# The end of the first stage in another order: logarithm, quotient, roots, and two operations moved into the search

### Which function is being tuned?

```
x = x + tanh(g_xattn) * wkv(time_decay, time_first, layernorm(x), ctx)     # 8 x 256 tokens of 512
x = x + tanh(g_ffn) * moe(layernorm(x))

wkv, per channel, over the 256 tokens of a sequence (k = layernorm(x), v = ctx):
    y_t = (e1 * aa + exp(u + k_t) * v_t) / (e1 * bb + exp(u + k_t))        # running maxima left out
moe: logits = x @ Wg + bg; the best 2 of 4 experts, softmax over them
    for each expert: the 512 tokens with the largest weight among those assigned to it
        y = (gelu(tok @ W1[e]) @ W2[e]) * weight, added to the rows of the tokens
```

### Which lines change?

Seven moves at the end of the first stage. (1) In the loop of ScalarE the sums of squares of tiles 11 and 12 move behind the last logarithm and root. (2) The last quotient goes from GpSimd to VectorE. (3) The three constants of VectorE are made ahead of it. (4) Statistics and moments of the last three tiles are interleaved. (5) The roots of their variances go from GpSimd's power to ScalarE's Ln and Exp. (6) The last copy of router sums stands ahead of the copy of row tile 14. (7) Two operations on `rest` go from ahead of the search into its rounds 5 and 6, and three that stood in rounds 5 to 7 go to rounds 7 to 9.

```diff
@@ -771,6 +773,14 @@
                 some = slice(part * UN // 2, (part + 1) * UN // 2)
                 nc.scalar.copy(lgt[:, some], ps[:, PL, some]).then_inc(s_ltc, 1)
 
+            def last_roots():
+
+                some = slice(EDGE2[NG - 1], TT)
+                act.wait_ge(s_mv2, TT - EDGE2[NG - 1])
+                nc.scalar.activation(var2[:, some], mv2[:, :, 1], ACT.Ln, bias=eps[:, :]).then_inc(s_lnv2, 1)
+                act.wait_ge(s_lnv2, 1)
+                nc.scalar.activation(r2_all[:, some], var2[:, some], ACT.Exp, scale=-0.5).then_inc(s_r2last, 1)
+
             def w1_half_row(j):
 
                 act.wait_ge(s_w1, START + 16)
@@ -789,14 +799,19 @@
                 if u > 0:
                     for t in rows_out(u - 1):
                         take_rows(t)
-                        sum_squares(t)
+                        if u < UNITS - 2:
+                            sum_squares(t)
+                if u == UNITS - 1:
+                    sum_squares(TT - 5)
                 if u in SUMS:
                     w1_half_row(SUMS.index(u))
...
                     router_copy(0)
             take_rows(TT - 3)
+            sum_squares(TT - 4)
+            router_copy(1)
             take_rows(TT - 2)
-            router_copy(1)
+            last_roots()
             take_rows(TT - 1)
             w1_half_row(len(SUMS))
             act.wait_ge(b_shift, 1)
@@ -921,24 +936,25 @@
             def scales2(g):
 
                 some = slice(EDGE2[g], EDGE2[g + 1])
-                if g < NG - 1:
-                    pool.wait_ge(s_sq2, EDGE2[g + 1])
-                    hold(pool, "pool")
-                    nc.gpsimd.tensor_scalar(var2[:, some], sq2[:, some], 1.0 / D, EPS, ALU.mult, ALU.add).then_inc(s_var2, 1)
-                else:
-                    pool.wait_ge(s_mv2, EDGE2[g + 1] - EDGE2[g])
-                    hold(pool, "pool")
-                    nc.gpsimd.tensor_scalar(var2[:, some], mv2[:, :, 1], EPS, None, ALU.add).then_inc(s_var2, 1)
+                pool.wait_ge(s_sq2, EDGE2[g + 1])
+                hold(pool, "pool")
+                nc.gpsimd.tensor_scalar(var2[:, some], sq2[:, some], 1.0 / D, EPS, ALU.mult, ALU.add).then_inc(s_var2, 1)
                 pool.wait_ge(s_var2, g + 1)
                 nc.gpsimd.tensor_tensor(r2_all[:, some], var2[:, some], mhalf[:, some], ALU.pow).then_inc(s_r2, 1)
-                if g == NG - 1:
-                    nc.gpsimd.tensor_scalar(neg2[:, some], mv2[:, :, 0], -1.0, None, ALU.mult).then_inc(s_neg2, 1)
+
+            def last_means():
+
+                pool.wait_ge(s_mv2, TT - EDGE2[NG - 1])
+                hold(pool, "pool")
+                nc.gpsimd.tensor_scalar(neg2[:, EDGE2[NG - 1]:TT], mv2[:, :, 0], -1.0, None, ALU.mult).then_inc(s_neg2, 1)
 
             def norm2(t):
 
-                pool.wait_ge(s_r2, max(g for g in range(NG) if EDGE2[g] <= t) + 1)
                 if t >= EDGE2[NG - 1]:
+                    pool.wait_ge(s_r2last, 1)
                     pool.wait_ge(s_neg2, EDGE2[NG - 1] + 1)
+                else:
+                    pool.wait_ge(s_r2, max(g for g in range(NG) if EDGE2[g] <= t) + 1)
                 if t >= RING:
                     g = group_of(t - RING)
                     pool.wait_ge(s_xn2st[g], 16 * len(runs(FIRST[g], FIRST[g + 1])))
@@ -949,7 +965,8 @@
             for u in range(UNITS):
                 if u in SCALES1:
                     scales1(SCALES1[u])
-                quotient(u)
+                if u < UNITS - 1:
+                    quotient(u)
                 if u in SCALES2:
                     scales2(SCALES2[u])
                 for t in ROWS_IN.get(u, ()):
@@ -959,7 +976,7 @@
             norm2(8)
             scales2(NG - 2)
             norm2(9)
-            scales2(NG - 1)
+            last_means()
             def share_top(count, m):
 
                 pool.wait_ge(c_wtop, START + count)
@@ -1133,42 +1150,65 @@
                     dve.wait_ge(setup_p, 2)
                     nc.vector.tensor_tensor(wg_c[:, :, :], wg_raw[:, :, :], wg_mean[:, :].unsqueeze(1).to_broadcast([P, CT, E]),
                                             ALU.subtract).then_inc(setup_d, 1)
-            residual(UNITS - 1)
-            for i, t in enumerate(range(EDGE2[NG - 1], TT)):
+            def last_quotient():
+
+                u = UNITS - 1
+                dve.wait_ge(s_r, u + 1)
+                dve.wait_ge(s_num, u + 1)
+                dve.wait_ge(s_x1t, u - 1)
+                some = slice(0, length(u))
+                nc.vector.tensor_tensor(y_a[:, u % 2, some], num[:, u % 2, some], rden[:, u % 2, some], ALU.mult).then_inc(s_y, 1)
+
+            def last_stats(t):
+
+                i = t - EDGE2[NG - 1]
                 if t < FIRST[NG - 1]:
                     dve.wait_ge(s_x1, t + 1)
...
                     dve.wait_ge(s_row, t + 1)
                     nc.vector.bn_stats(bn2[:, i, :], ps[:, PR[t], :]).then_inc(s_bn2, 1)
-            for i in range(TT - EDGE2[NG - 1]):
+
+            def last_moments(t):
+
+                i = t - EDGE2[NG - 1]
                 dve.wait_ge(s_bn2, i + 1)
                 nc.vector.bn_aggr(mv2[:, i, :], bn2[:, i, :]).then_inc(s_mv2, 1)
 
...
             nc.vector.memset(ones16[:, :], 1.0).then_inc(setup_d, 1)
             dve.wait_ge(s_cst, 16)
             nc.vector.tensor_copy(tri16[:, :], cst[:, C_TRI:C_TRI + P]).then_inc(setup_d, 1)
             nc.vector.tensor_copy(group16[:, :], cst[:, C_GRP:C_GRP + P]).then_inc(setup_d, 1)
+            last_quotient()
+            residual(UNITS - 1)
+            last_stats(TT - 3)
+            last_stats(TT - 2)
+            last_moments(TT - 3)
+            last_stats(TT - 1)
+            last_moments(TT - 2)
+            last_moments(TT - 1)
...
             dve.wait_ge(s_ltt, 2)
             dve.wait_ge(s_r2, 1)
             step(nc.vector.tensor_tensor(lg[:, 0:SPT, :], routed[:, 0, 0:SPT],
                                          r2_all[:, 0:SPT].unsqueeze(2).to_broadcast([P, SPT, E]), ALU.mult))
-            dve.wait_ge(s_r2, NG)
+            dve.wait_ge(s_r2, NG - 1)
+            dve.wait_ge(s_r2last, 1)
             step(nc.vector.tensor_tensor(lg[:, SPT:inner, :].rearrange("p (q b) e -> p q b e", b=CT), routed[:, 1:NG - 1],
                                          r2_all[:, SPT:inner].rearrange("p (q b) -> p q b", b=CT).unsqueeze(3)
                                          .to_broadcast([P, NG - 2, CT, E]), ALU.mult))
@@ -1253,10 +1293,14 @@
                 elif r == 4:
                     scales_of(1, 0)
                 elif r == 5:
+                    step(nc.vector.tensor_tensor(rest[:, :, :], prob_e, vals[:, :, :, 1], ALU.subtract))
+                elif r == 6:
+                    step(nc.vector.tensor_scalar(rest[:, :, :], rest[:, :, :], 2048.0, None, ALU.mult))
+                elif r == 7:
                     step(nc.vector.tensor_copy(vals[:, :, :, 2], rest[:, :, :]))
-                elif r == 6:
+                elif r == 8:
                     step(nc.vector.tensor_tensor(rest[:, :, :], rest[:, :, :], vals[:, :, :, 2], ALU.subtract))
-                elif r == 7:
+                elif r == 9:
                     step(nc.vector.tensor_scalar(vals[:, :, :, 3], rest[:, :, :], 2048.0, None, ALU.mult))
 
             def lane(r):
@@ -1265,8 +1309,6 @@
             nc.vector.tensor_copy(vals[:, :, :, 0], cst[:, C_TOK:C_TOK + TT].unsqueeze(1).to_broadcast([P, E, TT]))
             step(nc.vector.tensor_tensor(prob[:, :, :], pex[:, :, :], over_experts(psum_r[:, :]), ALU.mult))
             step(nc.vector.tensor_copy(vals[:, :, :, 1], prob_e))
-            step(nc.vector.tensor_tensor(rest[:, :, :], prob_e, vals[:, :, :, 1], ALU.subtract))
-            step(nc.vector.tensor_scalar(rest[:, :, :], rest[:, :, :], 2048.0, None, ALU.mult))
             dve.wait_ge(b_lanes, 1)
             spread = ps[:, 0, :]
             for r in range(ROUNDS):
```

More of the change, by code:

```diff
@@ L328, in program @@
         s_r2 = sem("r2_ready")
+        s_lnv2 = sem("last_logarithms_ready")
+        s_r2last = sem("last_r2_ready")
         s_xn2 = sem("xn2_ready")
@@ L1143, in _ @@
                     nc.vector.bn_stats(bn2[:, i, :], ps[:, PR[t], :]).then_inc(s_bn2, 1)
-            for i in range(TT - EDGE2[NG - 1]):
+            def last_moments(t):
+                i = t - EDGE2[NG - 1]
                 dve.wait_ge(s_bn2, i + 1)
                 nc.vector.bn_aggr(mv2[:, i, :], bn2[:, i, :]).then_inc(s_mv2, 1)
+            nc.vector.memset(ones16[:, :], 1.0).then_inc(setup_d, 1)
+            dve.wait_ge(s_cst, 16)
+            nc.vector.tensor_copy(tri16[:, :], cst[:, C_TRI:C_TRI + P]).then_inc(setup_d, 1)
+            nc.vector.tensor_copy(group16[:, :], cst[:, C_GRP:C_GRP + P]).then_inc(setup_d, 1)
+            last_quotient()
[6 more added lines that the diff above has]
+            last_moments(TT - 1)
             steps = [0]
@@ L1162, in _ @@
             inner, edge = TT - SPT, CT - SPT
[L1163 to L1166, removed]
```

### What did one profiled run look like?

One profiled execution on the slowest core, in us unless ns is written; L12 is line 12 of the kernel. 1 busy time (PEld: TensorE's weight loads), 2 busy tenths in 40 slices (PEclk: granted clock), 3 DMA queues, 4 the chain that ended last, 5 costly groups with the idle time before them and its releaser, 6 DMA issues.

```text
span 493.7 us, 7252 instructions
## 1 busy us (share of the span) xinstructions
PE 418.9 (85%) x2009; PEld 200.7 (41%) x2009; DVE 316.3 (64%) x608; ACT 252.8 (51%) x382; POOL 115.1 (23%) x128
## 2 busy tenths in 40 slices
PE   3578877710189999999999999999999999999992
PEld 2344433300044444444444444444444444444440
DVE  7989999788759993291788338278823727771000
ACT  6547688876425447671455676154469524440000
POOL 0857736751031003132000312100031210001111
PEclk9978899965589999999999999999999999999997
DMA  7893011399034406629100754800083220000311
GB/s 267 315 391 121 17 71 41 144 301 397 32 85 151 189 0 242 207 38 343 24 1 0 282 164 105 282 16 0 1 324 122 34 31 1 0 0 1 42 23 21
DMA packets 23123, 59.57 MB, mean 121 GB/s; under 512 B 1280, under 2 KB 1408, under 8 KB 21056
## 3 DMA queue, kind: packets, MB, share of 16 engines
q1 hardware_dynamic: 19008, 50.15, 27.3%
q0 software_dynamic: 3664, 8.65, 8.6%
q10 hardware_dynamic: 432, 0.54, 0.3%
HBM read 46.76 MB, written 12.58 MB: 120 GB/s over the span
## 4 chain that ended last, share of the span: by engine, by line
PE 70%; DVE 18%; issue 4%; ACT 4%; POOL 1%; DMA 1%; ACTq 0%; DVEq 0%; POOLq 0%
PE ps L656 34%; PE ps L671 34%; DVE arena L1045 6%; DVE arena L1064 2%; DVE bn L1030 2%; DVE arena L1278 2%; DVE arena L1075 1%; PE ps L619 1%; DMA arena<-xn_table,idx 1%; ACT rows L747 1%; ACT arena L763 1%; DVE arena L1060 1%; ACT arena L766 1%; POOL arena L976 0%; DVE arena L1333 0%
## 5 line engine op out<-in xcount | busy, mean ns | idle before, releaser
L656 PE MATMUL ps<-arena,early 128*128 128x512 f16 x768 | 166.4, 379 | 1.3 <-ACT arena L839 1.3
L671 PE MATMUL ps<-arena 128*128 128x512 f16 x768 | 167.4, 379 | 0.0
L656 PEld LDWEIGHTS ps<-arena,early 128*128 x768 | 75.0, 98 | 92.0 <-issue 2.2
L671 PEld LDWEIGHTS ps<-arena 128*128 128x128 f16 x768 | 74.9, 98 | 88.6
L854 ACT ACTIVATE arena<-ps,up 128x512 f32<-128x512 f32 x64 | 44.0, 687 | 84.0 <-PE ps L656 80.0
L1404 DVE TENSOR_SCALAR arena<-ps,yscale 128x512 f32<-128x512 f32 x16 | 12.0, 750 | 82.7 <-PE ps L671 61.3
L985 POOL DMA_INDIRECT result<-arena,idx x16 | 28.1, 1755 | 158.0 <-DVE arena L1404 143.7
L849 ACT ACTIVATE arena<-rows,down x64 | 45.6, 712 | 30.1 <-PE ps L671 30.1
L1389 DVE SCALAR_TENSOR_TENSOR arena<-arena,h_down 128x512 f32 x64 | 48.1, 751 | 9.6 <-DVE arena L1387 0.8
L1364 DVE SCALAR_TENSOR_TENSOR early<-w_raw,down,early 128x2048 f16<-128x2048 f32 x16 | 36.9, 2346 | 25.8 <-ACT early L812 22.3
L976 POOL DMA_INDIRECT arena<-xn_table,idx x16 | 16.7, 1047 | 140.7 <-DVE plist L1347 137.0
(11 more groups left out here) (168 smaller groups left out, 382.0 us busy)
## 6 DMA issues: line engine op xcount, KB each, us to landing
w_raw<-in_L_ffn_W SPq DMA_DIRECT2D x4, 4096.0 KB, 14.3
rows<-in_L_ffn_W SPq DMA_DIRECT2D x3, 4096.0 KB, 16.3
rows<-in_L_ffn_W SPq DMA_DIRECT2D x4, 1024.0 KB, 11.2
result<-rows SPq DMA_DIRECT2D x3, 1024.0 KB, 6.9
early<-in_ctx SPq DMA_DIRECT2D x2, 1024.0 KB, 6.3
rows<-in_x SPq DMA_DIRECT2D x2, 1024.0 KB, 11.1
xn_table<-arena SPq DMA_DIRECT2D x4, 512.0 KB, 3.6
xn_table<-arena SPq DMA_DIRECT2D x2, 1024.0 KB, 7.6
```

What stands on the lines that cost most here:

```text
L656: last = nc.tensor.matmul(ps[:, PH[q], :], w[:, k, at], t[:, k, :], start=n == 0, stop=n == 3 * CT - 1)
L671: last = nc.tensor.matmul(ps[:, PY[s % 2], :], h[:, t, s * P:(s + 1) * P], w[:, t, :], start=t == 0 and n == 0, stop=t == HT - 1 and n == 2)
```

### How long did it take before?

| what | us |
|---|---|
| time, median of 3 (lowest to highest) | 495.68 (495.61 to 496.16) |
| profiled execution: its own time / span in the trace | 495.46 / 493.7 |
| last residual, VectorE L1075, begins | 96.01 |
| last quotient, GpSimd L919: begins, takes | 95.25, 0.72 |
| three constants of VectorE (L1163 to L1166): begin, end | 99.52, 99.89 |
| a one-column Exp of ScalarE (L706) | 0.202 |
| second count of the search, and the tenth (L1278): begin | 108.55, 125.52 |
| a round: r = 2, 3, 4 / r = 5, 6, 7 / r = 8 | 2.04 / 2.12, 2.16, 2.13 / 2.05 |
| last magnitudes of the second matrix (L833): third piece begins, takes | 125.28, 1.89 |
| the list is taken (L1342) | 135.12 |
| first up product on TensorE (L656) begins | 145.79 |

### What was expected?

TensorE was taken as the limit from 145.79 us on, its first up product waiting for VectorE's serial chain. Terms of 0.48, 0.9 and 0.3 us summed to 1.7 us, giving 494.0 us, range 493.3 to 495.0.

### Faster or slower?

Change in run time: -0.23%.

| what | before | after |
|---|---|---|
| time, median of 12 (lowest to highest), us | 495.66 (495.52 to 496.16) | 494.49 (494.21 to 496.37) |
| ratio, 95% interval | | 0.9977 (0.9969 to 0.9986) |
| profiled execution: its time / span, us | 495.46 / 493.7 | 494.21 / 492.4 |

The kernel became 1.17 us faster; 1.7 us had been forecast. The highest value of 496.37 is one execution of twelve, the others end at 494.67. The profiled execution of the kernel before, at 495.46 us, is a little quicker than all twelve of its times here. First the timeline of the changed kernel at the end of the first stage: start and duration in us, engine, line, operation, out<-in, and in brackets the idle time before it with what ended it. It answers to the earlier trace rows.

The account below looks back on a forecast made before the run.

Parts of the forecast that it names:

- whatever comes off VectorE's serial chain: Last layer norm, router, ten search rounds, list, gather: time taken off there should come off the kernel's end.
- The way to a slower kernel: End of first stage: postponed square sums and VectorE's constants and quotient delay statistics and stores; about 496.8 us, slower 0.05.
- First term: Way to the last moments: moving a sum of squares starts ScalarE's logarithm, root and row copies earlier; gain 0.48 us.
- Second term: Between moments and router product: two small ScalarE operations, 0.55 to 0.75 us, replace GpSimd's 1.60 us; gain about 0.9 us.
- The quotient: Last quotient on idle VectorE, about 0.4 us behind 0.37 us of constants, ends before GpSimd's did and limits nothing.
- Third term: Search: about 0.5 us off ahead of the first count, about 0.2 us given back in two rounds; net 0.3 us.

### Why was the prediction right in direction and too large?

**The main cause.** The kernel is 1.17 us faster because the router product behind the last layer norm begins 1.32 us earlier, and TensorE's first long product waits for the chain behind it. Two moves do that: ScalarE's new order and the roots on ScalarE. With the roots put back on GpSimd alone the kernel took 496.31 us (0.07% over the kernel before beside it, at 495.96 us): the new order alone brings nothing, even if one takes off the 0.29 us by which one round of the search was longer there. With ScalarE's old order put back alone it took 495.40 us (0.11% under): the roots alone bring about half. The changed kernel was 0.23% and 0.27% under in its two comparisons. No run alters the earlier constants or the interleaving of statistics and moments alone; in the traces the statistics and moments took 2.18 us from beginning to end where they took 2.10 us, so the interleaving gained nothing.

**What bounds the kernel.** The forecast that whatever comes off VectorE's serial chain (router, search, list) comes off the end was right: the list came 1.18 us earlier, the first long product 1.12 us, and the time fell by 1.17 us. The way to a slower kernel that the forecast named, postponed squares that hold up ScalarE's last copies and roots, did not come about: the statistics began earlier, and the roots 0.03 us behind the moments.

**First term, ScalarE's order: right, 0.48 us forecast.** A sum of squares stood ahead of ScalarE's last logarithm and was to go behind it. The statistics began 0.57 us earlier and the moments ended 0.49 us earlier. That is the size against one execution of the kernel before. How late ScalarE comes to the last logarithm differs between executions: 0.59 us behind the last numerator's start in one and 0.92 us in another, both with the old order. In two executions of the changed kernel it was 0.11 us in both.

**Second term, the roots: right, 0.9 us forecast.** ScalarE's logarithm and exponential were to replace GpSimd's sum and power. From the end of the moments to the router product it is 0.69 us instead of 1.52 us, 0.83 us gained. The forecast had 1.60 us because it took the moments as ready at 99.46; there GpSimd's row normalization ended (98.69 + 0.77 us), and the moments ended at 99.54. It also priced only GpSimd's own sum and power (0.25 and 0.88 us, with hand-overs). In the new order, in which the postponed squares delay GpSimd, a row normalization would have stood in front of them when the moments came: with the roots put back alone, the router product began 2.25 us behind the moments. So undoing the move costs more than it brought.

**The quotient: right that it limits nothing.** With the last quotient back on GpSimd the ratio was 0.9973, as with the changed kernel beside it, and the list was taken 0.01 us later.

**Third term, the search: wrong.** Two operations on `rest` were to leave the time ahead of the first count for later rounds of the search. The forecast took 0.5 us off ahead of the first count and gave 0.2 us back in later rounds, net 0.3 us. The first count gained 0.40 us over the expert weights (1.75 us behind their beginning instead of 2.15 us): TensorE's spread, which it reads, was there, but VectorE began 0.15 us behind its end, not 0.05 us. Then the search ran into GpSimd's six row normalizations (128 x 512 each). They begin 1.0 us behind the beginning of the expert weights in either kernel and take 4.6 us. Two one-column operations that read two tensors in SBUF, the first round's candidate and the second round's next bound, started inside a GpSimd row and ended with it: 0.63 and 0.61 us, where they take 0.16 us each with GpSimd's rows cut to 4 columns. In the kernel before, the candidate came as a row ended and took 0.16 us, and the next bound took 0.51 us and ended with the same sixth row. So first to third count took 4.87 us instead of 4.48 us, and 0.39 of the 0.40 us were gone. The later rounds took 0.16 us more, nearly as forecast. So the term is -0.14 us in the traces (router product to list 34.20 us instead of 34.06 us) and nothing that the times show: with the two operations put back ahead of the search the kernel took 494.60 us, ratio 0.9973. Whether the move would be worth 0.3 us without GpSimd's rows beside it, no run shows.

**The sum.** 1.7 us were forecast from terms of 0.48, 0.9 and 0.3 us; the traces show 0.49, 0.83 and -0.14 us, which is the 1.18 us by which the list came earlier, against 1.17 us measured. The step that failed is that a gap closed ahead of the search shortens the search's end. It took for granted that the first rounds keep their length when they begin earlier, and did not ask where GpSimd's rows end: the second round's next bound ended 5.6 us behind the beginning of the expert weights before and after.

### What carries over to other kernels?

When an operation comes off a chain of small VectorE operations, look what GpSimd does in the same time: the chain may be pinned to the end of GpSimd's work, and then the freed time only becomes a longer wait, as 0.39 of 0.40 us did here. A small power on GpSimd at the end of a stage can be worth moving to ScalarE's logarithm and exponential, above all when GpSimd has long rows queued in front of it: here the way from the moments to the router product was 0.69 us on ScalarE, 1.52 us on GpSimd when it was free, and 2.25 us behind a row. And ScalarE should keep work that nobody waits for behind the last operation of the chain; but look who waits for the postponed work, here GpSimd.

### What did the runs show of the hardware?

The forecast did not expect that a VectorE operation on one column is held until a GpSimd row ends. In all seven traces with full GpSimd rows the second round's next bound ended within 0.01 us of GpSimd's sixth row (108.58 and 108.57, 109.92 and 109.92, 109.13 and 109.12 in three of them); with GpSimd's rows cut to 4 columns it fell to 0.16 us, and the kernel to 493.77 us. Such a wait stands in the operation's own duration and not as idle time ahead of it. The moved subtraction fits that too: ahead of the search it took 0.58 us and ended at 106.19, just behind the end of GpSimd's first row (105.31 + 0.82 = 106.13); inside the search, with GpSimd silent, it took 0.26 us. Not only operations with two tensors are slower beside a row: `spot`, which reads one tensor and a scalar, took 0.42 us in the kernel before, from 107.25 to 107.67 with a row ending at 107.65, and 0.23 us in the changed kernel, where it began as one row gave way to the next (105.53).

The Trainium skill, "SBUF — State Buffer", section "SBUF: two separate sides", says that VectorE and GpSimd share a pair of SBUF ports as an exclusive lock, held for the whole instruction, which a VectorE operation with two SBUF inputs has to win against a GpSimd operation that reads SBUF. These traces agree: the waits end where GpSimd's rows end (the fourth at 106.30 + 0.77 = 107.07, the first round's candidate at 106.44 + 0.63 = 107.07).
